# Mixing product by tokens, and softmax sums joined on VectorE in three of six blocks

### Which function is being tuned?

```python
q = proj(features, Wq, bq); k = proj(features, Wk, bk); v = proj(features, Wv, bv)
def attend(kk, vv):
    a = softmax(einsum('nqd,nkd->nqk', q, kk), axis=-1)
    return einsum('nqd,cd->nqc', einsum('nqk,nkd->nqd', a, vv), Wz) + bz
x = attend(kb, vb) + attend(ka, va) + features        # kb, ka: keys of the image before, after
t = _to_tokens(x)
t = t + _L1_attn_ref(_ln_t(t), Wk, Wq, Wv)           # linear attention: no softmax
t = t + _L1_ffn_ref(_ln_t(t), gate_w, gate_b, weight1, weight2)
# _L1_attn_ref: K, Q, V of 8 heads from x; out = sum over heads of Q (K^T V)
# _ln_t: (v - mean) / sqrt(var + 1e-05) over the 64 channels of a token
```

### What was edited?

The state of the tokens now stays in a tile of its own (`t_tok`). The mixing product takes the state before the layer norm as the stationary operand and the mixing matrix as the moving one, and gives tokens by channels. VectorE multiplies the product by each token's inverse deviation and adds it to `t_tok`. The mean over channels is taken out of the mixing matrix's factor once, ahead of the loop. The second layer norm reads `t_tok`, and three units (`new`) bring the state back to channels. Units of transposes per image are nine, and were twelve. In the blocks whose sums are those of the first attention, VectorE joins its three batch sums in one reduction (`merge`), and TensorE has two ones pieces there, where it had four. The plan's tile numbers move too.

```diff
-DEN_AT, NORM_DEN_AT, PROJECT_AT, RESIDUAL_AT = (2, 4, 5, 7), 8, 14, 16
+DEN_AT, NORM_DEN_AT, PROJECT_AT, RESIDUAL_AT = (2, 4, 6, 6), 7, 12, 13
...
+        MERGED, MERGED_DEN_AT, MERGED_NORM_AT = (0, 1, 2), (5, 9), 10
+        SHIFT_AT = (71, 86, 87, 89)
...
-        IN_AT, BACK_AT = ((16, 18, 19), (66, 68, 70)), ((48, 52, 53), (98, 100, 101))
-        SUM_AT, CENTRE_AT, SQUARE_AT = (25, 72), (25, 75), ((33, 34, 38), (78, 79, 81))
-        VAR_AT, RSTD_AT, NORM_AT = (39, 82), (41, 88), (42, 92)
-        for r in range(2):
-            plan += [(IN_AT[r][i], "in", (r, i), "a") for i in range(NT // 3)]
-            plan += [(BACK_AT[r][i], "back", (r, i), "a") for i in range(NT // 3)]
-        plan += [(47, "gram", (), "v"), (50, "gram_v", (), "a"), (55, "mix", (), "v")]
-        plan += [((58, 60, 63)[c], "mixed", (c,), "v") for c in range(NCH)]
-        plan += [((103, 106)[c], "logits", (c,), "v") for c in range(COLS // 2 // LCH)]
+        IN_AT, NEW_AT, BACK_AT = (16, 18, 21), (67, 74, 80), (91, 97, 98)
+        SUM_AT, CENTRE_AT, SQUARE_AT = (24, 63), (24, 65), ((34, 36, 37), (72, 74, 79))
+        VAR_AT, RSTD_AT, NORM_AT = (40, 81), (42, 86), (42, 88)
+        plan += [(IN_AT[i], "in", (i,), "a") for i in range(NT // 3)]
+        plan += [(46, "gram", (), "v"), (48, "gram_v", (), "a"), (52, "mix", (), "v")]
+        plan += [((54, 60, 62)[i], "mixed", (i,), "v") for i in range(NT // 3)]
+        plan += [(NEW_AT[i], "new", (i,), "a") for i in range(NT // 3)]
+        plan += [(BACK_AT[i], "back", (i,), "a") for i in range(NT // 3)]
+        plan += [((100, 104)[c], "logits", (c,), "v") for c in range(COLS // 2 // LCH)]
...
-                sp.wait_ge(read_v, n * L_V + (UNITS + upto("mixed")))
+                sp.wait_ge(read_a, n * L_A + upto_a("new"))
                 sp.dma_start(t_all[:, image, :], t_now[:, :]).then_inc(t_saved, 16)
...
-                c, = what
                 pe.wait_ge(mix_copied, n * 2 + 2)
-                pe.wait_ge(read_a, n * L_A + upto_a("back", 0))
-                last = nc.tensor.matmul(bank[:, 0:CHUNK], mix_m[:, :], xn[:, c * CHUNK:(c + 1) * CHUNK],
-                                        start=True, stop=True)
+                for x in range(3):
+                    m = 3 * what[0] + x
+                    last = nc.tensor.matmul(bank[:, x * P:(x + 1) * P], t_now[:, m * P:(m + 1) * P], mix_m[:, :],
+                                            start=True, stop=True)
...
+        def merge(dve, n, sbi):
+
+            m = sbi - 1
+            dve.wait_ge(sum_v, n * SUM_V + (BATCHES * sbi + 2))
+            dve.wait_ge(den_done, n * SBS + (sbi + 1))
+            nc.vector.tensor_reduce(acc_m[:, :], acc_v[:, m % 2:m % 2 + BATCHES, :].rearrange("p r i -> p i r"),
+                                    AX.X, ALU.add).then_inc(merged, 1)
...
-                cols = slice(what[0] * CHUNK, (what[0] + 1) * CHUNK)
-                nc.vector.tensor_tensor(t_now[:, cols], t_now[:, cols], bank[:, 0:CHUNK], ALU.add).then_inc(read_v, 1)
+                some = slice(6 * what[0], 6 * what[0] + 6)
+                by_token = bank[:, 0:3 * P].rearrange("p (m c) -> p m c", c=C)
+                nc.vector.tensor_tensor(by_token, by_token, per_channel(rstd[:, some]), ALU.mult).then_inc(scaled, 1)
+                dve.wait_ge(scaled, n * (NT // 3) + (what[0] + 1))
+                nc.vector.tensor_tensor(t_tok[:, some, :], t_tok[:, some, :], by_token, ALU.add).then_inc(read_v, 1)
...
+                    if kt == 0 and sbi - 1 in MERGED:
+                        merge(dve, n, sbi)
+                    if kt == (MERGED_NORM_AT if sbi - 1 in MERGED else NORM_DEN_AT):
                         normalise(n, sbi)
```

More of the change, by code:

```diff
@@ L198, in attend @@
         probs_v = sb("probs_v", [P, 2 * BATCH, SB])
-        acc_v = [sb(f"acc_v{b}", [P, SB]) for b in range(BATCHES + 1)]
+        acc_v, acc_m = sb("acc_v", [P, BATCHES + 1, SB]), sb("acc_m", [P, SB])
         probs_g = [sb(f"probs_g{r}", [P, SB]) for r in range(RING // 2)]
@@ L223, in attend @@
         qk_t = sb("qk_t", [P, HEADS // 2, 2 * C])
+        head_mean = sb("head_mean", [P, HEADS // 2])
         gate, gate_b = sb("gate", [P, 2 * EXPERTS]), sb("gate_b", [P, 1])
@@ L226, in attend @@
         xn = sb("xn", [P, COLS])
-        x_tok, sq = sb("x_tok", [P, 2 * NT, C]), sb("sq", [P, 2 * NT, C])
+        t_tok, x_tok, sq = (sb(n, [P, 2 * NT, C]) for n in ("t_tok", "x_tok", "sq"))
         tok_sum, tok_mean, tok_var, log_var, rstd = (sb(n, [P, 2 * NT]) for n in ("tok_sum", "tok_mean", "tok_var", "log_var", "rstd"))
@@ L237, in attend @@
         s_ready, exp_done, pv_done = sem("s_ready"), sem("exp_done"), sem("pv_done")
-        sum_v, add_g, den_done = sem("sum_v"), sem("add_g"), sem("den_done")
+        sum_v, merged, add_g, den_done = sem("sum_v"), sem("merged"), sem("add_g"), sem("den_done")
         recip_done, y_done, y_free, y_summed = sem("recip_done"), sem("y_done"), sem("y_free"), sem("y_summed")
@@ L248, in attend @@
             "sum_done", "mean_done", "centred", "squared", "var_done", "log_done", "rstd_done", "normalised"))
-        mix_copied = sem("mix_copied")
+        mix_copied, scaled = sem("mix_copied"), sem("scaled")
         logits_stored, tok_stored = sem("logits_stored"), sem("tok_stored")
@@ L259, in acc_of @@
         def acc_of(sbi, part):
-            return acc_v[BATCHES if part == 0 and sbi % 2 else part]
+            return acc_v[:, BATCHES if part == 0 and sbi % 2 else part, :]
         def probs_of(t):
@@ L277, in attend @@
         UNITS = len(shift_units)
-        SHIFT_AT = (72, 80, 88, 90)
+        MERGED, MERGED_DEN_AT, MERGED_NORM_AT = (0, 1, 2), (5, 9), 10
+        SHIFT_AT = (71, 86, 87, 89)
         plan = []
@@ L299, in attend @@
         L_A = L - L_V
-        assert L % 2 == 0 and plan[-1][3] == plan[-2][3] == "v"
+        assert plan[-1][3] == plan[-2][3] == "v"
         def bank_of(i):
-            return u_ps[(UNITS + i) % 2]
+            return u_ps[i % 2]
         def reads_before(i, engine):
@@ L317, in wait_bank @@
         def wait_bank(pe, n, i):
-            former = plan[i - 2]
-            seen = reads_before(i - 1, former[3]) if i >= 1 else -1
             if i < 2:
-                seen = i - 1
-            if former[3] == "v":
-                pe.wait_ge(read_v, n * L_V + (UNITS + seen))
+                pe.wait_ge(read_v, n * L_V + UNITS)
+            elif plan[i - 2][3] == "v":
+                pe.wait_ge(read_v, n * L_V + (UNITS + reads_before(i - 1, "v")))
             else:
-                pe.wait_ge(read_a, n * L_A + seen)
+                pe.wait_ge(read_a, n * L_A + reads_before(i - 1, "a"))
         block = ctx.enter_context(nc.Block())
@@ L428, in unit_products @@
             elif kind == "in":
[L429 to L432, removed]
+                pe.wait_ge(t_written, n * NSB + 1)
+                for x in range(3):
+                    m = 3 * what[0] + x
+                    last = nc.tensor.transpose(bank[:, x * P:(x + 1) * P], t_now[:, m * P:(m + 1) * P], ident[:, :])
+            elif kind in ("new", "back"):
+                if kind == "new":
                     pe.wait_ge(read_v, n * L_V + (UNITS + upto("mixed")))
+                else:
+                    pe.wait_ge(normalised, n * 2 + 2)
+                tokens = t_tok if kind == "new" else x_tok
                 for x in range(3):
[L435 to L441, removed]
+                    m = 3 * what[0] + x
                     last = nc.tensor.transpose(bank[:, x * P:(x + 1) * P],
-                                               x_tok[:, 2 * m:2 * m + 2, :].rearrange("p h c -> p (h c)"), ident[:, :])
+                                               tokens[:, 2 * m:2 * m + 2, :].rearrange("p h c -> p (h c)"), ident[:, :])
             elif kind == "gram":
@@ L462, in unit_products @@
             elif kind == "mixed":
-                c, = what
                 pe.wait_ge(mix_copied, n * 2 + 2)
-                pe.wait_ge(read_a, n * L_A + upto_a("back", 0))
-                last = nc.tensor.matmul(bank[:, 0:CHUNK], mix_m[:, :], xn[:, c * CHUNK:(c + 1) * CHUNK],
-                                        start=True, stop=True)
+                for x in range(3):
+                    m = 3 * what[0] + x
+                    last = nc.tensor.matmul(bank[:, x * P:(x + 1) * P], t_now[:, m * P:(m + 1) * P], mix_m[:, :],
+                                            start=True, stop=True)
             elif kind == "logits":
                 c, = what
-                pe.wait_ge(read_a, n * L_A + upto_a("back", 1))
+                pe.wait_ge(read_a, n * L_A + upto_a("back"))
                 for r in range(2):
@@ L490, in before @@
             m = (sbi - 1) % SBS
-            return m // NSB, m % NSB, y_ps[m % 2], [acc_of(m, 0), acc_of(m, 1), acc_of(m, 2), acc_g[m % 2]]
+            parts = [acc_g[m % 2], acc_m] if m in MERGED else [acc_of(m, 0), acc_of(m, 1), acc_of(m, 2), acc_g[m % 2]]
+            return m // NSB, m % NSB, y_ps[m % 2], parts
```

(53 more changed lines are left out.)

### Where does the old version spend its time?

One profiled execution on the slowest core, in us unless ns is written; L12 is line 12 of the kernel. 1 busy time (PEld: TensorE's weight loads), 2 busy tenths in 40 slices (PEclk: granted clock), 3 DMA queues, 4 the chain that ended last, 5 costly groups with the idle time before them and its releaser, 6 DMA issues. The chain is left out here.

```text
span 1983.7 us, 86363 instructions
## 1 busy us (share of the span) xinstructions
PE 1816.5 (92%) x34568; PEld 1089.0 (55%) x34568; DVE 1433.5 (72%) x1303; ACT 1536.5 (77%) x2243; POOL 1529.9 (77%) x818
## 2 busy tenths in 40 slices
PE   8489999999999999999999999999999999997667
PEld 4255555555555565555555555556565555554352
DVE  5467677777778776777777777777777777777654
ACT  6378788888888888888888888888888888886330
POOL 0169798888899898989898889889898989896210
PEclk9789999999999999999999999999999999998688
DMA  9811211111101112121211111111112121211376
GB/s 262 255 39 39 58 39 58 39 45 39 57 22 46 44 39 58 38 58 39 58 39 54 43 45 39 36 36 51 46 39 58 39 58 39 58 39 52 112 277 192
DMA packets 56013, 132.94 MB, mean 67 GB/s; under 512 B 15723, under 2 KB 16619, under 8 KB 54827
## 3 DMA queue, kind: packets, MB, share of 16 engines
q1 hardware_dynamic: 55355, 126.07, 20.7%
q10 hardware_dynamic: 240, 0.88, 0.2%
HBM read 78.10 MB, written 38.63 MB: 59 GB/s over the span
## 5 line engine op out<-in xcount | busy, mean ns | idle before, releaser
L669 POOL TENSOR_TENSOR sampled_acc_g<-sampled_acc_g,sampled_probs_g 128x768 f32<-128x768 f32 x672 | 1246.1, 1854 | 89.1 <-ACT sampled_probs_g L624 44.8
L483 PE MATMUL sampled_s_ps<-sampled_q,sampled_k 97*32 97x384 f16 x13840 | 896.2, 332 | 57.1 <-ACT sampled_probs_g L624 36.8
L824 DVE TENSOR_REDUCE sampled_acc_v<-sampled_probs_v 128x768 f32<-128x2304 f32 x288 | 810.9, 2816 | 179.9 <-ACT sampled_probs_v L624 164.8
L624 ACT ACTIVATE sampled_probs_v<-sampled_s_ps 128x768 f32<-128x768 f32 x864 | 699.6, 810 | 146.7 <-PE sampled_s_ps L483 102.7
L624 ACT ACTIVATE sampled_probs_g<-sampled_s_ps 128x768 f32<-128x768 f32 x864 | 701.2, 812 | 125.0 <-PE sampled_s_ps L483 99.6
L483 PEld LDWEIGHTS sampled_s_ps<-sampled_q,sampled_k 97*32 97x32 f16 x13840 | 335.5, 97 | 335.0 <-ACT sampled_probs_g L624 112.6
L570 PE MATMUL sampled_y_ps<-sampled_probs_v,sampled_v 128*32 128x192 f32 x6912 | 451.8, 333 | 0.0
L570 PE MATMUL sampled_y_ps<-sampled_probs_g,sampled_v 128*32 128x192 f32 x6912 | 448.3, 330 | 0.6 <-issue 0.6
L669 POOL TENSOR_TENSOR sampled_acc_g<-sampled_probs_g 128x768 f32<-128x768 f32 x96 | 193.9, 2020 | 94.5 <-ACT sampled_probs_g L624 94.5
L570 PEld LDWEIGHTS sampled_y_ps<-sampled_probs_g,sampled_v 128*32 128x32 f32 x6912 | 210.4, 111 | 98.4 <-issue 27.6
L570 PEld LDWEIGHTS sampled_y_ps<-sampled_probs_v,sampled_v 128*32 128x32 f32 x6912 | 196.6, 111 | 115.3 <-issue 56.6
(11 more groups left out here) (161 smaller groups left out, 1353.6 us busy)
## 6 DMA issues: line engine op xcount, KB each, us to landing
t_all<-sampled_t_now SPq DMA_DIRECT2D x17, 576.0 KB, 3.3
sampled_q<-qk_hi SPq DMA_DIRECT2D x66, 144.0 KB, 2.8
sampled_k<-qk_hi SPq DMA_DIRECT2D x66, 144.0 KB, 3.1
sampled_v<-v_scr SPq DMA_DIRECT2D x33, 288.0 KB, 3.6
x_in<-in_x SPq DMA_DIRECT2D x32, 288.0 KB, 4.6
sampled_feat<-in_x SPq DMA_DIRECT2D x32, 288.0 KB, 4.3
x_tok_scr<-sampled_x_tok SPq DMA_DIRECT2D x16, 576.0 KB, 2.8
out<-sampled_f_later SPq DMA_DIRECT2D x32, 288.0 KB, 4.2
```

The source lines that it names most:

```text
L483: last = nc.tensor.matmul(s_ps[t % 2][g * CI:(g + 1) * CI, b, 0:HALF], k[j][:, kt * P + g * CI:kt * P + (g + 1) * CI], q[j][:, cols], star ...
L624: nc.scalar.activation(probs_of(t).rearrange("p (b i) -> p b i", b=2), s_ps[t % 2][:, :, 0:HALF], ACT.Exp).then_inc(exp_done, 1)
L669: nc.gpsimd.tensor_tensor(acc[:, :], first, probs_of(t), ALU.add).then_inc(add_g, 2 if kt == 3 else 1)
L824: nc.vector.tensor_reduce(acc_of(sbi, done % BATCHES)[:, :], probs_v[:, low:low + BATCH, :].rearrange("p r i -> p i r"), AX.X, ALU.add).th ...
```

### What were the times without the change?

| | before |
|---|---|
| median of 3 runs | 1987.38 us (1978.92 to 1993.55) |
| profiled execution, its own time | 1987.35 us |
| its span in the trace | 1983.7 us |
| PE busy (TensorE matmuls) | 1816.5 us, 92% |
| DVE busy (VectorE) | 1433.5 us, 72% |
| ACT busy (ScalarE) | 1536.5 us, 77% |
| POOL busy (GpSimd) | 1529.9 us, 77% |

### What did the forecast say?

TensorE was taken to bound the kernel where the change acts. Savings of 4.4 us an image less a new 2.8 us wait gave 1.6 us, 26 us in all: 1961 us, range 1928 to 1989.

### Did it help?

Change in run time: +3.4%.

The changed kernel takes 2054.93 us (median of 4 runs, 2049.03 to 2057.37), the kernel before in the same comparison 1990.47 us. The ratio is 1.034 (95% interval 1.031 to 1.037): 64 us slower. I had predicted 1961 us, so the sign is wrong too.

What follows compares the result with a forecast made beforehand.

Steps and rivals of the forecast that it cites:

- What leaves TensorE: Per image, six ones pieces of 0.32 us (1.9 us) and three transpose units of 0.55 us (1.65 us) come off TensorE.
- TensorE's wait for the copy of the gram matrix goes: TensorE's 0.88 us wait for the gram copy should go, as that copy now stands ahead of VectorE's sum.
- A new wait ahead of gram: Before the gram products, TensorE was to wait 2.8 us an image, as a join moves VectorE's normalisation back about 2 us.
- VectorE has room on average: VectorE could take three joins of 2.82 us an image on average, though one falls where it had 0.91 us idle.
- the joins make VectorE late at more places than gram: Way to a slower end: late joins lose 5 us an image against 4.4 won, 1997 us; over 1% slower, 0.08.
- The store of the token state: On VectorE it now lands just ahead of the residual, named as one place of lateness, with no size of its own.

### Why was the prediction wrong?

The main cause: VectorE's three joins of 2.82 us an image, in stretches where VectorE had no time left. With the joins taken out of the changed kernel, it takes 1976.1 us against 2054.9 us: the joins cost 79 us, and the token form with its plan wins 12 us against the kernel before. The worst is the third join (tile 54). With it alone taken out the kernel takes 2009.0 us. This join falls where the new plan has put VectorE's mixing work (six passes of 0.56 us), the token sums and a normalisation. In the image of the timeline VectorE then works from 942.77 to 961.4 us with no pause over 0.3 us, through what the plan gives it from tile 53 to tile 65, and the batch sum that frees ScalarE's buffers for tile 72 ends 2.43 us too late. ScalarE stops, TensorE stops for 1.99 us, and then its clock goes to half for 3.4 us. Tiles 66 to 78 take 14.4 us where they took 10.7. The same join in the old plan costs nothing in these tiles (10.7 us).

Point by point:

- **What leaves TensorE (right in kind, too large).** The prediction counted 0.32 us for each ones piece and 0.55 us for each transpose unit, 3.5 us an image. TensorE does lose this work, but a stretch shortens by it only where TensorE is what the others wait for. Tiles 18 to 30 hold the first joined block's pieces and took 11.2 us without joins and 10.7 us with them: 0.5 us for two pieces, against 0.64 counted. The token form as a whole gave 0.5 us an image (107.1 to 106.6), not the 1.65 us of its transposes plus the 0.88 us of the gram wait: the stretch of the mixing products, tiles 48 to 66, won 2.3 us, but tiles 78 to 108 lost 1.4, and no run isolates why.
- **TensorE's wait for the copy of the gram matrix goes (right).** It was 0.88 us an image, and the list of waits no longer has it.
- **A new wait ahead of gram, 2.8 us (right place, too large).** TensorE waited 0.76 us there, and ScalarE 0.88 us earlier, for the variance. Tiles 42 to 48, which hold the gram products, became 1.6 us longer, 0.5 us of it without any join. The delay of VectorE was there (join at 925.20, variance right behind it, no pause between), but I had taken the tiles to run on at full speed up to gram. They were held back themselves, by the wait for the variance and by one of 0.97 us that TensorE had for GpSimd's sum.
- **"VectorE has room on average" (the step that failed).** The prediction priced the joins by VectorE's idle time over the whole run. The average was true: VectorE is busy 77% of the span even after the change. In tiles 54 to 66, though, it is now busy for 11.6 of 13.0 us, and was for 7.2 of 14.4. I laid only the second join against the timeline of the engine. The third I never placed: I did not add up, from the diff's tile numbers, a batch sum, the join, the three mixing reads of two passes each, the next batch sum, the token sums and the normalisation between tiles 53 and 65. By durations of the kernel before that is 2.8 + 2.8 + 6 x 0.56 + 2.8 + 1.5 + 2.4 = 15.7 us from the start of the sum at tile 53 to the start of the one at tile 65, against 13.5 us that those twelve tiles took before and 12.9 in the changed kernel. The prediction named "the joins make VectorE late at more places than gram" as the way to a slower end, at 1997 us: right in kind, short by 58 us.
- **The clock (missed altogether).** The sum had no term for it. The clock records show 44 us of half clock in the attention stage before and 143 us after: 89 at the turn from one image to the next, 55 behind tile 72. In the kernel before, images without half clock took 106.0 us, those with 3.4 us of it 107.2 and those with 6.8 us 108.6, so 1 us of half clock goes with about 0.35 us. Over 14 executions of that kernel, with 139 to 175 us of half clock in the whole of each (worked out from span and granted clock), it goes with 0.28 us; behind tile 72 it is 0.42 (1.43 us for 3.4). So 99 us more of it make 28 to 42 us, an estimate from these numbers and about half of the loss. At tile 72 it is shown directly: with joins of half the columns TensorE stopped for 0.96 us instead of 1.99, the clock stayed at 2.4 GHz, and tiles 72 to 78 took 5.6 us instead of 7.0. The Trainium skill ("TensorE: Matmul & The Clock Gate", What's actually happening) says that the half level is the default and that TensorE's activity lifts it; the trace agrees in so far as each of the 31 drops in the changed kernel's attention stage began during a stop of TensorE of 2.0 to 3.6 us or at most 1.9 us after it.
- **The store of the token state, which now lands just ahead of the residual (rightly left as a side matter).** VectorE waited 0.17 us for it there.

That the length of the joins is the cause, and not their waits or the later ones pieces, is shown by the kernel whose joins cover 384 of 768 columns, with the rest left out: 1993.5 us. So half joins cost 17 us over none (1976.1), and whole ones 79. The loss is not in proportion: with half joins ScalarE still stops at tile 72, but for 1.40 us and not 2.43, and the clock stays whole behind it.

The joins alone in the kernel before took 2013.3 us, 1.3% slower. There most of the loss stands in tiles 36 to 42: the variance of the tokens comes behind the second join, ScalarE stops 1.83 us for it, and TensorE waits 1.53 us for GpSimd's sum, which a joined block asks for first. The half clock was 48 us in all there, 24 of them behind this stop, and only 4 us more than in the kernel before, so the waits cost the time and not the clock. The new plan, which asks for the variance a tile later and the inverse deviation too, has only 0.88 us of the first.

What stays open: why the half clock at the turn of the images doubled from 44 to 89 us. It was 61 us without joins, 68 with two and 72 with half joins, but 24 with the joins alone in the kernel before, each in one traced execution. TensorE's stop at the turn was 2.7 to 3.3 us in the kernel before, 3.2 to 3.8 in the token form without joins and 2.5 to 3.1 with the joins alone. So the joins do not do it by themselves, and no run isolates the wait that decides it.

### What carries over to other kernels?

Moving work to an engine with 20 to 30% of idle time pays only where that idle time lies: add up the engine's work between the two releases around the new place, from the plan's positions, and compare it with the time that these tiles take. A change that moves two kinds of work at once must be laid out so with both, since here the token form alone won 12 us, the joins alone cost 26, and the two together cost 64. When TensorE is the bottleneck, price a stop of about 2 us of it as more than its length, because the half clock behind it took another 1.4 us.

### What did the runs show of the hardware?

The clock of TensorE reacted to stops that look alike on the page. At tile 72 a stop of 0.92 to 0.97 us (half joins) was followed by no drop in any of the 16 images, and one of 1.97 to 2.00 us (whole joins) by 3.4 us at the half level in every one. Ahead of gram, with the joins alone in the kernel before, a stop of 1.51 to 1.56 us was followed by a drop in 7 of 16 images. At the turn of the images the kernel before had TensorE idle for 2.7 to 3.3 us, and there the clock fell at 10 of 15 turns; the stops with a drop (2.71 to 3.33 us) and those without (2.77 to 3.15) overlap in length. VectorE's reduction of 128x2304 to 128x768 took 2.82 us, five mixing passes of 0.56 us. The Trainium skill ("VectorE: DVE Perf Modes", Rules for kernel authors) calls `tensor_reduce` the slowest operation of VectorE. The trace does not bear this out at equal size: a reduction of 128x1152 took 1.35 us, and a `tensor_tensor` of 128x1152 took 1.35 us in the last stage and 1.38 to 2.91 us in the token normalisation of the kernel before. So the join is long by its size and not by its rate.
